# Batch 0's diffusion summed in PSUM over scaled neighbours, and new orders on all engines

### What does this kernel compute?

```python
def L0(y, zX, zY, zR):
    lap_x = y_left - 2.0 * y + y_right          # reflect at the borders of a row
    lap_y = y_up   - 2.0 * y + y_down           # reflect at the first and last row
    return zX * lap_x + zY * lap_y + zR * y * (1.0 - y)
x = x + L0(x, zX, zY, zR)
x = x + pooled(x)        # softmax(mask(tanh(x W1 + b1) v)) @ x / count
x = x + (x @ W[subject].T + b[subject])
x = x + layernorm(x + relu(x @ Wd[p] + bd[p]) @ Wu[p] + bu[p]) * g[p] + b[p]
```

### Which lines change?

For batch 0, VectorE now makes the sum of the left and right neighbours, ScalarE writes it scaled by zX into the PSUM bank of the tile, and TensorE adds two products to it: one in fp32 with a tridiagonal matrix (the centre coefficient on the diagonal, zY beside it), and one in fp32r for the edge rows, which are scaled by zY and split into a rounded part and a rest, stacked in 64 rows. ScalarE squares x; VectorE adds the square times -zR to the bank and writes x1. Loads of scalars and edge rows move from SyncE's queue to ScalarE's, loads of batch 1 and of the constants have other waits, four products of zeros stand ahead of the sums instead of three, and the constants for the biases are made later. Scalars of a batch are read from the table directly instead of from a copy. The carry's products and sums have their own semaphores. All five engines get written-out orders for the opening, the first, the steady and the last batches; the last part below is the beginning of the steady order of TensorE.

```diff
             def sum_rows(t):
-                pe.wait_ge(x_loaded[t // 2], 16)
-                if t >= 4:
-                    pe.wait_ge(rows_taken, (1, 2, 3, 5)[t - 4])
-                mm(row_ps[t], beside, xn[:, t // 2, t % 2, 1:D + 1], start=True, stop=False, skip_group_check=True)
+                pe.wait_ge(rows_seeded, t + 1)
                 if t == 0:
-                    pe.wait_ge(ends_made, 1)
-                    pe.wait_ge(edges_in, 64)
-                mm(row_ps[t], ends[:, t, :], edges, start=False, stop=True, skip_group_check=True
+                    pe.wait_ge(sides_made, 1)
+                mm(row_ps[t], sides, xn[:, t // 2, t % 2, 1:D + 1], start=False, stop=False, skip_group_check=True)
+                if t == 0:
+                    pe.wait_ge(ends_ready, 1)
+                    pe.wait_ge(edges_split, 2)
+                mm(row_ps[t], ends[:, t, :], edge_parts, start=False, stop=True, skip_group_check=True
                    ).then_inc(rows_summed, 1)
...
+            def square(c):
+                act.wait_ge(x_loaded[c], 16)
                 wait_past(act, l0_done, c - 1)
-                act.activation(own0[:, c % 2, :, :], xn[:, c, :, 1:D + 1], ACT.Identity,
-                               bias=cur[:, CENTRE:CENTRE + 1], scale=cur[:, MINUS_R:MINUS_R + 1]
-                               ).then_inc(c_done, 1)
+                act.activation(square0[:, c % 2, :, :], xn[:, c, :, 1:D + 1], ACT.Square).then_inc(squared, 1)
+
+            def seed_rows(c):
+                act.wait_ge(sides_added, c + 1)
+                act.wait_ge(rows_filled, min(2 * c + 2, 4))
+                wait_past(act, l0_done, c - 1)
+                for j in range(2):
+                    act.activation(row_ps[2 * c + j], xd[:, c % 2, j, :], ACT.Identity,
+                                   scale=scalar(Z_X, 0)).then_inc(rows_seeded, 1)
...
+            def make_sides():
+                dve.wait_ge(beside_made, 1)
+                dve.tensor_scalar(beside, beside, scalar(Z_Y, 0), None, ALU.mult).then_inc(beside_made, 1)
+                dve.wait_ge(beside_made, 2)
+                dve.scalar_tensor_tensor(out=sides, in0=strip[:, 1:P + 1], scalar=scalar(CENTRE, 0),
+                                         in1=beside, op0=ALU.mult, op1=ALU.add).then_inc(sides_made, 1)
+
+            def split_edges():
+                dve.wait_ge(edges_scaled, 1)
+                dve.wait_ge(edges_split, 1)
+                dve.tensor_tensor(edge_parts[EDGE:2 * EDGE, :], edges_y, edge_parts[0:EDGE, :].bitcast(F32),
+                                  ALU.subtract).then_inc(edges_split, 1)
+
+            def add_sides(c):
+                dve.wait_ge(halo, c + 1)
+                wait_past(dve, rows_seeded, 2 * c - 2)
+                dve.tensor_tensor(xd[:, c % 2, :, :], xn[:, c, :, 0:D], xn[:, c, :, 2:D + 2],
+                                  ALU.add).then_inc(sides_added, 1)
...
+            def first_diffuse(q, c):
+                dve.wait_ge(squared, c + 1)
                 for j in range(2):
                     dve.wait_ge(rows_summed, 2 * c + j + 1)
-                    ins = dve.scalar_tensor_tensor(out=xu[:, c, j, :], in0=row_ps[2 * c + j],
-                                                   scalar=cur[:, Z_Y:Z_Y + 1], in1=xu[:, c, j, :],
-                                                   op0=ALU.mult, op1=ALU.add)
+                    ins = dve.scalar_tensor_tensor(
+                        out=x1[q][:, :, 2 * c + j, :], in0=square0[:, c % 2, j, :].rearrange("p (k i) -> p k i", i=P),
+                        scalar=scalar(MINUS_R, 0), in1=row_ps[2 * c + j].rearrange("p (k i) -> p k i", i=P),
+                        op0=ALU.mult, op1=ALU.add)
                     ins.then_inc(rows_taken, 1)
...
             def steady(b, n, m, q):
                 transpose_alpha(n)
                 transpose_p(n, 1)
-                adapter_up(b, 1 - q, 3)
                 pool_blocks(n, q, 0, (0,))
+                adapter_up(b, 1 - q, 3)
                 pool_blocks(n, q, 0, (1,))
                 pool_blocks(n, q, 0, (2,))
                 linear(b, 1 - q, 4)
                 pool_blocks(n, q, 1, (0, 1))
                 pool_blocks(n, q, 1, (2,))
-                pool_blocks(n, q, 2, (0, 1))
                 adapter_up(b, 1 - q, 4)
+                pool_blocks(n, q, 2, (0, 1))
                 pool_blocks(n, q, 2, (2,))
```

More of the change, by code:

```diff
@@ L296, in blk, with run, scalar @@
             return slice(j * P, (j + 1) * P)
[L298 to L308, removed]
+        def run(opening, first, steady, last):
+            opening()
+            first()
+            for b in range(B - 2):
+                steady(b, b + 1, b + 2, 1 - b % 2)
+            steady(B - 2, B - 1, None, 1)
+            last()
+        def scalar(which, n):
+            return table[:, which, n:n + 1]
         block = ctx.enter_context(nc.Block())
@@ L415, in load @@
                     load_x(n + 1, c)
[L417 to L422, removed]
+            for c in range(NC):
+                load_first(c)
             load_constants()
             load_linear(0)
-            sp.wait_ge(rows_summed, 1)
             load_rows(0)
@@ L452, in diagonals @@
                                    pattern=[[-1, P + 2]], channel_multiplier=1).then_inc(strip_made, 1)
[L453 to L458, removed]
+                pool.wait_ge(edges_clear, 2)
+                for part in range(2):
+                    for side in range(2):
+                        ins = pool.affine_select(
+                            out=ends_f, in_=ends_f, compare_op=ALU.not_equal, fill=1.0,
+                            base=-EDGE * part - side * (NJ + S * (P - 1)), pattern=[[-1, NJ], [S, P]],
+                            channel_multiplier=1)
+                        if part + side < 2:
+                            link(ins)
+                ins.then_inc(ends_made, 1)
                 pool.wait_ge(ends_made, 1)
@@ L552, in rest_x2, with opening @@
                                    ALU.subtract).then_inc(x2l_ready, 1)
[L554 to L571, removed]
+            def opening():
+                constants()
+                open_slots()
@@ new lines, in first @@
+            def first():
+                add_below(1, 2)
+                add_below(1, 0)
+                add_below(1, 3)
+                add_below(1, 1)
+                left_and_right(1, 0)
+                left_and_right(1, 1)
+                rest_x2(0, 0, 0)
+                rest_x2(0, 0, 1)
+                rest_up_and_bias(0, 0)
+                rest_x2(0, 0, 2)
+                rest_x2(0, 0, 3)
+                left_and_right(1, 2)
+                left_and_right(1, 3)
+                root(0, 0)
@@ L572, in program, with steady @@
+            def steady(b, n, m, q):
+                root(b, 1)
                 if m is not None:
+                    add_below(m, 2)
                     add_below(m, 0)
+                finish(b, 0)
+                finish(b, 1)
+                if m is not None:
+                    add_below(m, 3)
                     add_below(m, 1)
[L575 to L579, removed]
@@ L617, in program, with last @@
-                if n is not None:
-                    root(n, 0)
+                root(b, 6)
+                root(b, 7)
+                finish(b, 7)
+                finish(b, 5)
+                finish(b, 6)
+                root(n, 0)
+            def last():
+                finish(LAST, 0)
+                root(LAST, 1)
+                root(LAST, 2)
+                finish(LAST, 1)
+                root(LAST, 3)
+                root(LAST, 4)
+                root(LAST, 5)
+                root(LAST, 6)
+                root(LAST, 7)
@@ L625, in _ @@
             diagonals()
-            run(pool, program)
+            run(opening, first, steady, last)
         @block.tensor
@@ L809, in adapter_up, with opening @@
                 ins.then_inc(u_ps, 1)
-            def program(b, n, m, q):
-                if n is None and m is None:
-                    adapter_up(b, 1 - q, 3)
[L814 to L818, removed]
-                    adapter_up(b, 1 - q, 6)
-                    linear(b, 1 - q, 7)
-                    adapter_up(b, 1 - q, 7)
-                    return
-                if n is None and b is None:
-                    pe.wait_ge(dve_setup, 1)
-                    for _ in range(3):
-                        mm(cbank, rows[:, 0:P], rows[:, :], start=True, stop=True)
-                    pe.wait_ge(beside_made, 1)
-                    for t in range(6):
-                        sum_rows(t)
-                    pe.wait_ge(const_made, 1)
+            def opening():
+                fill(ys[0][:, :])
+                fill(ys[1][:, :])
+                fill(ys[2][:, :])
+                fill(cbank)
+                sum_rows(0)
+                sum_rows(1)
+                sum_rows(2)
+                sum_rows(3)
+                transpose_x1(0, 0, 0)
+                sum_rows(4)
```

(299 more changed lines are left out.)

586 lines of the change are left out of this document (214 added, 372 removed).

### What did one profiled run look like?

One profiled execution on the slowest core, in us unless ns is written; L12 is line 12 of the kernel. 1 busy time (PEld: TensorE's weight loads), 2 busy tenths in 40 slices (PEclk: granted clock), 3 DMA queues, 4 the chain that ended last, 5 costly groups with the idle time before them and its releaser, 6 DMA issues.

```text
span 618.9 us, 9325 instructions
## 1 busy us (share of the span) xinstructions
PE 574.5 (93%) x2934; PEld 441.4 (71%) x2934; DVE 478.4 (77%) x1168; ACT 335.5 (54%) x587; POOL 323.7 (52%) x279
## 2 busy tenths in 40 slices
PE   8995869999899998999899998999899998999996
PEld 2344756788659875788659885788658886688784
DVE  7536697679966998679956999679977899667456
ACT  4233457455746577465564657456664657445431
POOL 6543291368507673368516684187625684017421
PEclk8589879999999999999899999999999999999999
DMA  5576007693597457793596557892697656122362
GB/s 170 156 247 112 2 18 228 211 191 91 128 333 158 109 104 226 252 204 81 132 316 147 126 119 178 283 199 53 172 263 193 144 119 162 27 68 69 61 127 85
DMA packets 60000, 93.84 MB, mean 152 GB/s; under 512 B 10999, under 2 KB 15607, under 8 KB 59952
## 3 DMA queue, kind: packets, MB, share of 16 engines
q0 software_dynamic: 16544, 29.90, 29.6%
q1 hardware_dynamic: 34192, 46.58, 22.6%
q10 hardware_dynamic: 9216, 16.78, 7.4%
HBM read 61.26 MB, written 31.98 MB: 151 GB/s over the span
## 4 chain that ended last, share of the span: by engine, by line
PE 50%; DVE 37%; issue 7%; ACT 5%; POOL 1%; DMA 1%; SPq 0%; DVEq 0%; ACTq 0%; POOLq 0%
PE y L636 16%; DVE x2f L1451 9%; DVE xd L1316 6%; PE front_ps L672 6%; DVE xu L1284 6%; PE front_ps L695 5%; DVE x L1323 4%; DVE o_sb L1483 4%; PE front_ps L750 3%; PE front_ps L648 3%; DVE wtl L1418 2%; PE front_ps L680 2%; PE front_ps L686 2%; DVE stats L1467 2%; PE front_ps L636 2%
## 5 line engine op out<-in xcount | busy, mean ns | idle before, releaser
L533 POOL TENSOR_TENSOR norm<-norm 128x1 f32<-128x1 f32 x64 | 37.8, 591 | 187.2 <-DVE norm L1478 187.2
L636 PE MATMUL y<-wth,x2h 128*128 128x512 f32 x256 | 103.7, 405 | 10.6 <-DVE wtl L1418 10.6
L551 POOL TENSOR_TENSOR x2l<-x2f,x2h 128x1024 fp32r<-128x1024 f32 x32 | 81.9, 2561 | 45.6 <-ACT x2h L923 31.4
L636 PE MATMUL y<-wth,x2l 128*128 128x512 f32 x256 | 101.0, 395 | 0.0
L636 PE MATMUL y<-wtl,x2h 128*128 128x512 f32 x256 | 100.4, 392 | 0.0
L540 POOL DMA_DIRECT2D out<-o_sb x58 | 68.4, 1214 | 13.8 <-ACT o_sb L1054 10.5
L1467 DVE BATCH_NORM_STATS2 stats<-y 128x6 f32<-128x512 f32 x64 | 44.3, 692 | 39.3 <-PE y L636 39.3
L509 POOL TENSOR_TENSOR xd<-xn 128x1024 f32<-128x1024 f32 x28 | 61.7, 2206 | 24.7 <-DVE x L1323 16.6
L1451 DVE SCALAR_TENSOR_TENSOR x2f<-alb,small,front_ps 128x128 f32<-128x128 f32 x256 | 70.2, 337 | 2.2 <-POOL x2l L551 0.4
L750 PE MATMUL front_ps<-th_pt,x 128*128 128x129 f32 x512 | 68.2, 281 | 2.8 <-DVE x2f L1451 1.8
L750 PEld LDWEIGHTS front_ps<-th_pt,x 128*128 128x128 f32 x512 | 63.7, 191 | 9.3 <-DVE x2f L1451 6.2
(11 more groups left out here) (148 smaller groups left out, 1184.9 us busy)
## 6 DMA issues: line engine op xcount, KB each, us to landing
xn<-in_x SPq DMA_DIRECT2D x32, 512.0 KB, 11.3
out<-x ACTq DMA_DIRECT2D x58, 256.0 KB, 4.4
out<-o_sb POOLq DMA_DIRECT2D x58, 256.0 KB, 5.5
xu<-in_x SPq DMA_DIRECT2D x21, 512.0 KB, 11.0
xu<-in_x POOLq DMA_DIRECT2D x21, 512.0 KB, 7.6
wn<-in_L_cond_weight SPq DMA_DIRECT2D x8, 1024.0 KB, 5.4
wd<-in_L_cond_down_w SPq DMA_DIRECT2D x8, 256.0 KB, 5.3
wu<-in_L_cond_up_w SPq DMA_DIRECT2D x8, 256.0 KB, 4.1
```

The lines of the kernel that those rows point to most:

```text
L551: pool.tensor_tensor(x2l[q][:, k, :], x2f[:, k % 2, :], x2h[q][:, k, :].bitcast(F32), ALU.subtract).then_inc(x2l_ready, 1)
L636: ins = mm(dst, lhs, rhs, start=first and q == 0, stop=last and q == len(parts) - 1, skip_group_check=True)
```

### How long did it take before?

| what | value |
|---|---|
| median of 3 executions | 612.3 us (608.26 to 626.73) |
| profiled execution, span | 618.9 us |
| TensorE busy (matmul) | 574.5 us, 93% |
| VectorE busy | 478.4 us, 77% |
| ScalarE busy | 335.5 us, 54% |
| GpSimd busy | 323.7 us, 52% |
| mean granted TensorE clock | 0.964 |

### What happened to the run time?

The kernel now needs 3.5% less time.

The changed kernel takes 589.09 us in the median of four executions (584.63 to 590.43), against 610.28 us (604.66 to 626.73) of the kernel before. The ratio is 0.9651, with a 95% interval of 0.9574 to 0.9728: 3.5% faster, 21 us. That is at the low edge of the forecast range, against the 12 us forecast.

A forecast was written before the change was run, and what follows sets the result against it. The prediction took TensorE to set the pace in the opening and to be busy 97% to 100% of most of a steady batch. Opening, batch 0's middle and reordering gave 612.3 - 6 - 2 - 4 = 600 us, range 589 to 611.

The forecast's parts named there:

- Reordering can return little: 0.6 us in each of seven batches: Steady batches: the new order of every engine's work saves 0.6 us in each of seven batches, 4 us in all.
- Six us off the opening: Batch 0's opening: fp32r edge products save 10 us on TensorE, a later start of the sums costs 4.5; net 6 us.
- the 4.5 charged: Batch 0's opening: the sums start at 11 to 12 us instead of 7.1, charged as 4.5 us against the saving.
- Two us in batch 0's middle: Batch 0's middle, where TensorE waits 6.9 us for the bias and 4.9 for pooled sums: the new order gives 2 us.

### Why the direction was right and the sum wrong

The main cause of the gain: in the steady batches VectorE's wide operations no longer stand still for GpSimd's, and TensorE is filled. In the kernel before, VectorE's operations on 128 x 1024 elements with two inputs in SBUF stood still while GpSimd worked on tiles of that size. Over the steady part of the profiles the twelve of layer 0 in a batch (xu, x and xd, four of each) took 2.11, 1.75 and 1.57 us in the mean before and 1.29, 1.22 and 1.22 after, 6.8 us a batch less. A batch fell from 70.4 to 66.0 us, where TensorE is busy 65.7. With all old steady orders in the changed kernel it kept none of its gain (614.5 us against 611.9 of the kernel before). With those orders, and GpSimd's subtraction of 2.4 us made a copy of 1.04, it took 597.3 us (against 611.0 of the kernel before, timed beside it).

- **"Reordering can return little: 0.6 us in each of seven batches."** This step failed. It took TensorE's busy share of 97% to 100% in the fuller stretches of 20 us, and a named wait of 1.8 us a batch, for the limit of a whole batch; the stretch of 150 to 170 us, in the same trace, had 88%. Over a whole batch TensorE was busy 67.0 of 70.1 us, and the chain of waits ran through VectorE's stretched operations (2.7, 3.3 and 3.4 us, where the same ones took 1.2 to 1.3 elsewhere in the same batch). Both were there to be read before. The term was 4.4 us in each of six batches, about 26 us. The Trainium skill, "Perfetto Trace Analysis", section "Identifying the Most-Contended Engine", warns that matmul busy time is no good measure of how near TensorE is to its limit; this case agrees in so far as the same products were shown busy for 67.0 us of a batch before and 65.7 after.

- **"Six us off the opening."** This step failed too. It priced the old opening by a single profile whose granted clock was 0.51 from 11 to 35 us. A second profile of the same kernel held 1.00 there and reached the scores of batch 0 at 37.5 us instead of 48.9; the new opening reaches them at 41.2 to 43.4 in six profiles. The edge products did become cheap (0.50 us instead of 1.1 at full clock), so that a tile's two products took 1.5 us instead of 2.1. But the sums start 6.4 us later, and not the 4.5 charged: the last load for the table of scalars landed 7.1 us after its issue (3.5 in the kernel before), so the table was done at 11.4 us and the first PSUM write came after it. TensorE stood still for 5.1 us before its first sum, and in all six profiles of the new opening the granted clock was 0.50 to 0.66 from 10 to 20 us. The sums ended at 29.2 us, against 25.6 in the second profile of the kernel before. The timed ratio with the old steady orders, 1.0044 (0.9995 to 1.0094), leaves at most 0.3 us of gain for the opening and all else that was not put back, and allows up to 5.8 us of loss.

- **"Two us in batch 0's middle."** Not found. From batch 0's scores to batch 1's it is 64.4 and 62.1 us in the two profiles of the kernel before, and 67.7 in the changed one (62.9 to 66.4 in five more profiles with the same opening). The wait for the bias was 6.9 us in the first profile only and 3.5 in the second, as in the changed kernel; the one for the pooled sums went from 4.9 to 5.3. What came new is one of VectorE's wide operations that stood still for GpSimd: 4.86 us in the changed kernel and 4.83 with GpSimd's old order (67.7 and 66.4 us), 1.65 to 2.27 in the other four profiles (62.9 to 65.4 us), 1.28 and 1.62 in the kernel before.

- **Account.** Against the second profile of before (607.0 us) the changed one (588.3 us) is 18.7 us shorter: 27.7 us from six batches at 70.7 and 66.0 us, 9.3 us lost before batch 1's scores, 0.3 us gained after batch 7's. Against the first (618.9 us) it is 30.6: 25.9, 4.4 and 0.3. The timed difference of 21 us lies between; the openings differ from execution to execution. That 589 us still lies just inside the range is luck: 26 to 28 us from the steady batches instead of 4, and 4 to 9 us lost before batch 1's scores instead of 8 gained.

- **Who contributes.** Put back alone, GpSimd's steady order costs 3.0 us a batch, VectorE's 2.1 and TensorE's 1.0; the three sum to more than the 4.5 us of all together, since the first two bring back in part the same stalls (by the means of the wide operations 4.4 and 3.2 us a batch, against 6.3 with all orders put back). ScalarE's order was not tried alone. Why the clock fell in one opening and not in the other is open: the products and their waits ahead of it were alike (1.0 and 0.8 us of waiting for x).

### What carries over to other kernels?

An operation that takes twice as long in one place as in another is the first thing to look at: put the stretched rows beside what GpSimd did at that time, and order both engines so that their reads of SBUF do not meet, or so that the engine with time to spare comes second. Here one engine's order was not enough. Judge a busy engine's floor over a whole period and by the chain, not by its busiest stretch. Price an opening from more than one profile where its granted clock is low.

### What did the runs show of the hardware?

A GpSimd copy with one input (1.03 to 1.13 us) held a two-input VectorE operation up just as the two-input subtraction did: VectorE ended 1.07 to 1.09 us after it in both. In the other order, with VectorE first, GpSimd's sum of neighbours ended 1.75 us after VectorE, and alone it takes 1.88. VectorE's operations with one input in PSUM and one in SBUF were not touched: one of them, o_sb<-y,mv,g_row, began at 212.09 us of the kernel before, 0.01 us after a GpSimd subtraction of 2.39 us, and took 0.74 us; its mean is 742 ns in a batch of either kernel. The same program had a granted clock of 0.50 or of 1.00 from 20 to 30 us in two executions, which moved the scores of batch 0 by 11.4 us.
